# Front and layer 0 of a vision tower on eight cores: order of low and high parts, and the queues of the first loads

## The chip, the cores and the metric

One Trainium2 chip, all of its 8 cores. Each core computes one image of the batch on its own; the cores exchange nothing. The metric is the device time in microseconds of the slowest core. The kernel before takes 191.89 us (median of 3 runs, 191.62 to 193.89). The engines are named as in the profile: PE is TensorE, DVE is VectorE, ACT is ScalarE, POOL is GpSimd, SP is SyncE, which issues DMAs.

## The reference

An image is cut into 64 patches of 768 values, embedded in 192 columns, and two class rows are put ahead: 66 rows. Then a complex-valued attention (12 heads of 16) on the normalized rows, and four transformer layers with a relative position bias, 12 heads of 64, and a feed-forward of 768. Layers 1 and 3 add eight experts, two chosen for each row.

```python
    h = _L0_tok_ref(x, L0_tok_W, L0_tok_b, L0_tok_positions, L0_tok_cls_embedding)
    h = jnp.concatenate([jnp.broadcast_to(cls_tok, (h.shape[0], 1, h.shape[2])), h], axis=1)
    h = h + _L0_attn_ref(_layernorm(h, axis=-1), L0_attn_Wqr, L0_attn_Wqi, L0_attn_Wkr, L0_attn_Wki, L0_attn_Wv)
...
        sr = (jnp.einsum('bhqd,bhkd->bhqk', qr, kr) + jnp.einsum('bhqd,bhkd->bhqk', qi, ki)) * scale
        si = (jnp.einsum('bhqd,bhkd->bhqk', qi, kr) - jnp.einsum('bhqd,bhkd->bhqk', qr, ki)) * scale
        scores = jnp.sqrt(sr * sr + si * si)
        probs = jax.nn.softmax(scores, axis=-1)
...
        for i in range(L):
            nx = t5_layer_norm(h, ln1[i])
            q = (nx @ attn_q[i]).reshape(b, s, H, DK)
...
            scores = jnp.einsum('bqhd,bkhd->bhqk', q, k) + bias
            attn = jax.nn.softmax(scores, axis=-1)
...
            h = h + ctx @ attn_o[i]
            nx = t5_layer_norm(h, ln2[i])
            y = jax.nn.relu(nx @ ffn_wi[i]) @ ffn_wo[i]
            if i in MOE_LAYERS:
                y = y + moe_ffn(nx.reshape(-1, d), gate_w[mi], moe_w1[mi], moe_w2[mi]).reshape(b, s, d)
                mi += 1
            h = h + y
        return t5_layer_norm(h, ln_f)
```

## The kernel before

The weights of the four layers are 56 blocks of 128 x 1152 floats (576 KB each). Four of them, the output projections (o_raw), are used as they are. The other 52, called matrices here and numbered m = 0, 1, 2 ... in the order in which they are used (layer 0: qk0 = 0, qk1 = 1, v = 2, w1 = 3, w2 = 4; layer 1: 5, 6, 7, then its feed-forward and experts from 8 to 25), are each split into a **high part** (a copy rounded to fp32r, by ScalarE, `high_parts`) and a **low part** (the block minus its high part, `low_parts`, by VectorE or GpSimd, as the set `LOW_BY_POOL` says). TensorE then multiplies with both. A matrix lands in one of eight raw buffers, m % 8; buffers 6 and 7 are the tiles `tokw` and `wc_sb`, which first hold the patch weights and the weights of the complex attention. Its split lies in one of ten split buffers. So matrix m + 8 is only loaded once the low part of m is done.

Every engine runs a program written out by hand, in order; semaphores join them. How many high and low parts stand at each place of a program is given by tables: `HIGHS` (five places in each layer, on ScalarE), `POOL_LOWS` (three places, on GpSimd) and `DVE_LOWS` (one place, on VectorE). Each entry is the number up to which the parts are done there; the parts of the front are literals in the code.

SyncE issues all DMAs in one queue: the patches, the patch weights in three parts of 192 KB, buckets, rows, `wcomplex` (768 KB), features, and then the weight blocks. After the third block it waits for the position bias columns, stores them to DRAM (`bias_rows`), waits for that store, and loads them back spread over the rows (`bias`, L333 to L335), and only then goes on with the weights.

The front is a chain over all engines: patch product (PE), norm (DVE, POOL's `rstd_ln`), the complex queries and keys (`q_tok` by ACT at L747, `k_tok` by DVE), their transposes and products, square, root and softmax (`csq`, `mag`, `prob`), the context and `sq`, `h` on DVE (L1008, L1009), a second norm, whose `rstd` POOL ends at L384, and the transposes `x_transposes`. From these ScalarE makes `xT_hi` (in `x_main`) and VectorE the tail and `xT_lo` (in `x_tail`), the operands of layer 0. Layer 0's projections then need `q_tok` (DVE, L1022) and `k_tok` (ACT), one for each half. Where TensorE would wait, `warmth(n, where)` puts n matmuls of 128 x 512 on a tile of zeros.

Of the kernel before, what the change touches and what calls it, by code (L numbers as in the profile page):

```python
# [106 lines left out]
def vit_tower(nc, weights, patches, tok_w, rows, wcomplex, buckets, features, out):  # L107
    with ExitStack() as ctx:
# [298 lines left out]
        @block.tensor
        def _(pe):
# [73 lines left out]
            warmth(6, big[0])  # L482
            pe.wait_ge(in_bias, 16)
            mm(tp[1][0:H, 0:BIAS_COLS], rel_sb[:, :], oneh_sb[:, :], True, True).then_inc(bias_full, 1)
            warmth(2, big[0])
# [697 lines left out]
```

## Time and profile before

| what | value |
|---|---|
| median of 3 runs | 191.89 us (191.62 to 193.89) |
| the profiled execution | 192.59 us; span of its slowest core 191.0 us |
| spans of its eight cores | 186.5 to 191.0 us |
| busy on the slowest core | PE 174.4 (91%), POOL 121.4 (64%), ACT 116.3 (61%), DVE 107.5 (56%) |
| DMA | 35.36 MB, mean 185 GB/s |

The time of an execution is that of its slowest core plus what lies around its span, here 192.59 - 191.0 = 1.59 us. Times in the rows below are microseconds from the start of a core's span. In a timeline the text in brackets is how long the engine was idle before the row, and what ended that.

### The profile page before, as it was taken

To read this page: it belongs to the slowest core of one execution; us is meant where nothing else is said; L and a number is where in the kernel's file an instruction comes from. 1 tells how busy PE (TensorE), PEld (TensorE's weight loads), DVE (VectorE), ACT (ScalarE), POOL (GpSimd) and SP (SyncE) were. 2 spreads that over 40 slices of the span, in tenths; PEclk is the share of its full clock that TensorE was granted. 3 is DMA by queue.
4 is the path that set the end of the run, shared out by engine and by line. 5 is a ranking of instruction groups with operands and counts; after the bars stand their busy time and mean duration, and the time that the engine had idled before them with its cause. 6 is when DMAs were issued, how large, how long until landed. Compare 5 with 4: busy or idle time off the path is not lost.

```text
span 191.0 us, 4662 instructions; the slowest of 8 cores (186.5 to 191.0 us)
## 1 busy us (share of the span) xinstructions
PE 174.4 (91%) x1489; PEld 120.9 (63%) x1489; DVE 107.5 (56%) x256; ACT 116.3 (61%) x190; POOL 121.4 (64%) x84
## 2 busy tenths in 40 slices
PE   5895997799989989999999999898999999999990
PEld 1532563476656766677788967665576668778890
DVE  0134973236333273889999723632327389999562
ACT  3017975456767666599765746676567469993200
POOL 5010135950899955079999949599895408999601
PEclk9999696589999999999999999999999999999999
DMA  4993999993176574308999997635846330820000
GB/s 102 247 293 111 202 299 329 320 362 140 20 225 179 197 219 145 137 5 236 282 291 331 338 353 254 219 109 196 233 153 237 127 125 10 258 106 3 0 3 11
DMA packets 9979, 35.36 MB, mean 185 GB/s; under 512 B 1973, under 2 KB 2595, under 8 KB 9957
## 3 DMA queue, kind: packets, MB, share of 16 engines
q1 hardware_dynamic: 9957, 35.07, 59.0%
q8 instruction: 13, 0.21, 0.4%
q14 instruction: 9, 0.07, 0.1%
HBM read 35.01 MB, written 0.06 MB: 184 GB/s over the span
## 4 chain that ended last, share of the span: by engine, by line
PE 65%; DMA 12%; issue 5%; POOL 5%; SPq 4%; DVE 3%; ACT 3%; POOLq 0%; ACTq 0%; DVEq 0%
PE big L410 46%; PE sc L410 10%; PE tp L473 7%; DMA tokw<-weights 7%; DMA bias_rows<-bias_cols 5%; POOL split L281 4%; SPq L329 2%; ACT v_tok L747 1%; DVE rc L928 1%; DVE inv_diag L1030 1%; SPq L307 1%; ACT hid L858 1%; POOL rstd L350 1%; PE tp L468 0%; PE tp L410 0%
## 5 line engine op out<-in xcount | busy, mean ns | idle before, releaser
L281 POOL TENSOR_TENSOR split<-raw,split 128x1152 fp32r<-128x1152 f32 x27 | 81.2, 3032 | 10.2 <-DVE cw L947 6.0
L744 ACT ACTIVATE split<-raw 128x1152 fp32r<-128x1152 f32 x40 | 45.1, 1162 | 5.4 <-DMA raw<-weights 5.4
L410 PE MATMUL big<-split,xT_hi 128*66 128x384 f32 (+1 forms) x192 | 36.6, 364 | 2.7 <-ACT xT_hi L747 2.7
L281 DVE TENSOR_TENSOR split<-raw,split 128x1152 fp32r<-128x1152 f32 x13 | 26.2, 2024 | 2.2 <-POOL rstd L350 1.0
L410 PEld LDWEIGHTS big<-split,xT_hi 128*66 128x66 f32 (+1 forms) x192 | 16.6, 140 | 16.9 <-issue 14.2
L410 PE MATMUL big<-split,hidT_hi 128*66 128x192 f32 x240 | 25.4, 255 | 0.8 <-ACT hidT_hi L744 0.8
L410 PEld LDWEIGHTS big<-split,hidT_hi 128*66 128x66 f32 x240 | 21.7, 137 | 5.0 <-issue 4.8
L281 POOL TENSOR_TENSOR split<-wc_sb,split 128x1152 fp32r<-128x1152 f32 x6 | 18.2, 3032 | 8.1 <-DVE cw L947 6.1
L410 PE MATMUL big<-split,xT_lo 128*66 128x384 f32 (+1 forms) x96 | 21.3, 347 | 0.0
L410 PE MATMUL big<-warm 128*128 128x512 bf16 x56 | 18.5, 461 | 1.7 <-POOL warm L352 1.7
L858 ACT ACTIVATE hid<-big,rstd 66x384 f32<-66x384 f32 x20 | 10.7, 577 | 11.1 <-PE big L410 8.7
L410 PE MATMUL big<-split,hidT_lo 128*66 128x192 f32 x120 | 14.0, 252 | 0.0
L1064 DVE CAST hidT_hi<-tp 128x198 fp32r<-128x198 f32 x36 | 11.3, 355 | 4.3 <-PE tp L473 3.9
L924 DVE TENSOR_TENSOR hidT_lo<-tp,hidT_hi 128x198 fp32r<-128x198 f32 x40 | 12.5, 353 | 2.0 <-ACT hidT_hi L744 2.0
L1022 DVE TENSOR_SCALAR q_tok<-big,rstd 66x384 f32<-66x384 f32 x8 | 4.9, 613 | 15.1 <-PE big L410 15.1
L281 POOL TENSOR_TENSOR split<-tokw,split 128x1152 fp32r<-128x1152 f32 x3 | 8.0, 2651 | 7.5 <-DVE inv_diag L1030 7.5
L473 PE MATMUL tp<-ident,hid 66*128 66x66 f32 x120 | 11.3, 228 | 0.8 <-ACT hid L858 0.8
L349 POOL TENSOR_SCALAR rstd<-ms 66x1 f32<-66x1 f32 x9 | 1.9, 215 | 15.6 <-ACT sq L778 15.3
L410 PEld LDWEIGHTS big<-split,hidT_lo 128*66 128x66 f32 x120 | 11.7, 137 | 0.0
L410 PE MATMUL sc<-split,xT_hi 128*66 128x384 f32 (+1 forms) x64 | 11.7, 352 | 0.0
L473 PEld LDWEIGHTS tp<-ident,hid 66*128 66x128 f32 x120 | 9.6, 142 | 3.1 <-issue 2.9
L410 PEld LDWEIGHTS big<-split,xT_lo 128*66 128x66 f32 (+1 forms) x96 | 9.6, 140 | 2.6
(157 smaller groups left out, 272.4 us busy)
## 6 DMA issues: line engine op xcount, KB each, us to landing
raw<-weights SPq DMA_DIRECT2D x40, 576.0 KB, 5.8
tokw<-weights SPq DMA_DIRECT2D x6, 576.0 KB, 4.3
wc_sb<-weights SPq DMA_DIRECT2D x6, 576.0 KB, 4.9
o_raw<-weights SPq DMA_DIRECT2D x4, 576.0 KB, 9.0
wc_sb<-wcomplex SPq DMA_DIRECT2D x1, 768.0 KB, 7.0
tokw<-tok_w SPq DMA_DIRECT2D x3, 192.0 KB, 4.5
bias<-bias_rows SPq DMA_DIRECT2D x1, 204.2 KB
patch_sb<-patches SPq DMA_DIRECT2D x1, 198.0 KB, 2.7
```

What stands on the lines that cost most here:

```text
L281: engine.tensor_tensor(w[:, 1, :], raw[m % RAW_SLOTS][:, 0:SLOT], w[:, 0, :].bitcast(F32), ALU.subtract).then_inc(lo_ready[parity], 1)
L307: sp.dma_start(tokw_sb[:, ks, :], tok_w[:, ks, :]).then_inc(in_tok[part], 16)
L329: sp.dma_start(raw[m % RAW_SLOTS][:, 0:SLOT], weights[at]).then_inc(w_loaded[m % RAW_SLOTS], 16)
L350: return nc.gpsimd.tensor_tensor(dst, dst, exponent[:, :], ALU.pow)
L410: return nc.tensor.matmul(out_ap, lhsT, rhs, start=first, stop=last, **kw)
L473: last = nc.tensor.transpose(bank_ap[:, n * S:(n + 1) * S], src[:, j * 128:(j + 1) * 128], ident[0:S, 0:S])
L744: return nc.scalar.activation(dst, src, ACT.Copy)
L747: return nc.scalar.activation(dst, src, ACT.Identity, scale=scalar)
L858: nc.scalar.activation(hid[n % 2][:, b * HALF:(b + 1) * HALF], hid_banks(e)[b][0:S, 0:HALF], ACT.Gelu if e else ACT.Relu, scale=rstd[:, k: ...
L924: return nc.vector.tensor_tensor(dst, whole, hi.bitcast(F32), ALU.subtract)
L1022: nc.vector.tensor_scalar(tok["q"][:, half * HALF:(half + 1) * HALF], big[2 * half][0:S, 0:HALF], rstd[:, k:k + 1], None, ALU.mult).then_i ...
L1064: nc.vector.tensor_copy(hi[:, part_of[part], :], tiles(tp[part])).then_inc(hTd_ready, 1)
```

## The change

No product is added or removed but for warm-up matmuls. The edits are these:

- The first loads: ScalarE issues two of the three parts of the patch weights and `wcomplex`; SyncE keeps the rest, in another order.
- The bias columns' product stands behind the patch product, and ScalarE copies its result instead of VectorE. The bias's low part goes from GpSimd to VectorE, behind the complex softmax.
- High parts in the front: one instead of two ahead of the complex `q_tok`, and matrices 2 to 5 instead of 3 to 6 ahead of layer 0's `xT_hi`; matrix 6 follows behind it. In layers 1 to 3 most high parts stand one place later.
- Low parts: VectorE does one instead of two ahead of `mag`, matrix 2 between the second norm and layer 0's `q_tok`, and takes over matrices 6 and 13. GpSimd does two instead of three ahead of layer 0's diagonal and one instead of two behind it, and then waits for matrix 6.
- The scaling of `h` by the second norm goes from VectorE to ScalarE.
- Warm-up matmuls: more in the front (16 become 26 ahead of the probabilities, 5 become 9 ahead of layer 0's transposes), fewer from layer 1 on. The clearing of their tile goes from GpSimd to VectorE.
- The last norm: the epsilon is added by a 193rd column, and GpSimd does one operation less.

```diff
-LOW_BY_POOL = {m for m in range(len(SPLITS)) if 3 <= m < 14 or 27 < m < 40 or m % 2 and m > 14}
-
-POOL_LOWS = ((6, 8, 10), (13, 14, 14), (32, 34, 36), (39, 40, 40))
-DVE_LOWS = (3, 15, 28, 41)
-HIGHS = ((8, 9, 11, 12, 14), (15, 16, 18, 18), (32, 33, 35, 36, 38), (39, 40, 42, 42))
+LOW_BY_POOL = {m for m in range(len(SPLITS)) if 3 <= m < 13 and m != 6 or 27 < m < 40 or m % 2 and m > 14}
+
+POOL_LOWS = ((5, 6, 9), (12, 13, 13), (32, 34, 36), (39, 40, 40))
+DVE_LOWS = (7, 14, 28, 41)
+HIGHS = ((8, 9, 11, 12, 13), (14, 15, 17, 18), (32, 33, 35, 36, 37), (38, 39, 41, 42))
...
-            for part in range(3):
-                ks = slice(part * PATCH_K // 3, (part + 1) * PATCH_K // 3)
-                sp.dma_start(tokw_sb[:, ks, :], tok_w[:, ks, :]).then_inc(in_tok[part], 16)
-                if part == 0:
-                    sp.dma_start(buckets_sb[:, :], buckets).then_inc(in_bias, 16)
+            ks = slice(PATCH_K // 3, 2 * PATCH_K // 3)
+            sp.dma_start(tokw_sb[:, ks, :], tok_w[:, ks, :]).then_inc(in_tok[1], 16)
             sp.dma_start(rows_sb[:, :, :], rows).then_inc(in_rows, 16)
-            sp.dma_start(wc_sb[:, :], wcomplex).then_inc(in_cx, 16)
+            sp.dma_start(buckets_sb[:, :], buckets).then_inc(in_bias, 16)
...
             pool.wait_ge(bias_loaded, 16)
-            done(nc.gpsimd.tensor_copy(bias_split[:, 0], bias[:, :]))
-            pool.wait_ge(pT_ready, 2)
-            nc.gpsimd.tensor_tensor(bias_split[:, 1], bias[:, :], bias_split[:, 0].bitcast(F32), ALU.subtract).then_inc(bias_ready, 1)
+            pool.wait_ge(sub_ready, 2)
+            nc.gpsimd.tensor_copy(bias_split[:, 0], bias[:, :]).then_inc(bias_hi_ready, 1)
...
                     else:
+                        if layer == 0:
+                            pool.wait_ge(*low_done(6))
                         split_at = low_parts(nc.gpsimd, pool, 1, split_at, POOL_LOWS[layer][2])
...
+            pool.wait_ge(xt_full, 2 * k)
+            nc.gpsimd.memset(h_pad[:, D:D + 1], float(D * EPS_RMS) ** 0.5).then_inc(eps_ready, 1)
             pool.wait_ge(ms_ready, k - 1)
-            inverse_root(rstd[:, k:k + 1], ms[:, k:k + 1], EPS_RMS).then_inc(rstd_ready, 1)
+            nc.gpsimd.tensor_tensor(rstd[:, k:k + 1], ms[:, k:k + 1], exponent[:, :], ALU.pow).then_inc(rstd_ready, 1)
...
             pe.wait_ge(v_ready, 1)
-            warmth(5, big[3])
+            warmth(6, big[3])
+            pe.wait_ge(csq_ready, 2)
+            warmth(4, big[3])
             pe.wait_ge(csq_ready, 4)
...
                 if layer == 0:
-                    warmth(4, big[0])
+                    warmth(7, big[0])
                     pe.wait_ge(cvar_ready, 2)
-                    warmth(1, big[0])
+                    warmth(2, big[0])
                 else:
-                    warmth(4 if layer - 1 in MOE_LAYERS else 2, big[0])
+                    warmth(2, big[0])
...
+            for part in (0, 2):
+                ks = slice(part * PATCH_K // 3, (part + 1) * PATCH_K // 3)
+                act.dma_start(tokw_sb[:, ks, :], tok_w[:, ks, :]).then_inc(in_tok[part], 16)
+            act.dma_start(wc_sb[:, :], wcomplex).then_inc(in_cx, 16)
...
-            split_at = high_parts(0, 2)
+            split_at = high_parts(0, 1)
...
-            split_at = high_parts(split_at, 7)
+            split_at = high_parts(split_at, 6)
...
                 x_main(k)
                 if layer:
                     mean_square(k)
+                else:
+                    act.wait_ge(rstd_ready, 2)
+                    act.wait_ge(xt_full, 4)
+                    scaled(h[:, :], h[:, :], rstd_ln[:, 1:2]).then_inc(h_scaled, 1)
...
-            split_at = low_parts(nc.vector, dve, 0, split_at, 3)
+            split_at = low_parts(nc.vector, dve, 0, split_at, 2)
+            dve.wait_ge(bias_hi_ready, 1)
+            nc.vector.tensor_tensor(bias_split[:, 1], bias[:, :], bias_split[:, 0].bitcast(F32), ALU.subtract).then_inc(bias_ready, 1)
...
                 x_tail(k)
+                dve.wait_ge(rstd_ready, k + 2)
                 if layer == 0:
-                    dve.wait_ge(rstd_ready, 2)
-                    done(nc.vector.tensor_scalar(h[:, :], h[:, :], rstd_ln[:, 1:2], None, ALU.mult))
-                dve.wait_ge(rstd_ready, k + 2)
+                    split_at = low_parts(nc.vector, dve, 0, split_at, 3)
```

What this does to three places of the programs follows; the names' numbers are those of the buffers.

ScalarE, from the transposed probabilities (probT) of the complex attention to the high part of matrix 7 (in wc_sb), before:

```order
L744 ACTIVATE probT<-tp1 66x396
L744 ACTIVATE split3<-raw3 128x1152
L744 ACTIVATE split4<-raw4 128x1152
L744 ACTIVATE split5<-raw5 128x1152
L744 ACTIVATE split6<-tokw 128x1152
L747 ACTIVATE xT_hi<-tp0,feat_sb 128x66
L744 ACTIVATE split7<-wc_sb 128x1152
```

The same stretch on ScalarE now:

```order
L747 ACTIVATE probT<-tp1 66x396
L747 ACTIVATE split2<-raw2 128x1152
L747 ACTIVATE split3<-raw3 128x1152
L747 ACTIVATE split4<-raw4 128x1152
L747 ACTIVATE split5<-raw5 128x1152
L750 ACTIVATE xT_hi<-tp0,feat_sb 128x66
L750 ACTIVATE h_pad<-h_pad,rstd_ln 66x192
L747 ACTIVATE split6<-tokw 128x1152
L747 ACTIVATE split7<-wc_sb 128x1152
```

Matrix 2 has come in ahead of xT_hi, matrix 6 (in tokw) has gone behind it, and the scaling of h stands between.

TensorE, from the score products of the complex attention (sc01, big01) to layer 0's transposes of h_pad, before:

```order
L410 MATMUL big01<-kT2,qkT 66x132 x6
L410 MATMUL big3<-warm 128x512 x16
L478 MATMUL tp0<-ident,prob 66x66 x6
L478 MATMUL tp1<-ident,prob 66x66 x6
L410 MATMUL big3<-warm 128x512
L410 MATMUL big2<-v_tok,probT 66x16 x12
L410 MATMUL big01<-warm 128x512 x2
L410 MATMUL sc01<-bias_split,flip_r 66x198 x4
L410 MATMUL big01<-warm 128x512 x5
L466 MATMUL tp0<-ident,h_pad 128x66
```

The same stretch on TensorE now:

```order
L411 MATMUL big01<-kT2,qkT 66x132 x6
L411 MATMUL big3<-warm 128x512 x26
L479 MATMUL tp0<-ident,prob 66x66 x6
L479 MATMUL tp1<-ident,prob 66x66 x6
L411 MATMUL big3<-warm 128x512 x2
L411 MATMUL big2<-v_tok,probT 66x16 x12
L411 MATMUL big01<-warm 128x512 x2
L411 MATMUL sc01<-bias_split,flip_r 66x198 x4
L411 MATMUL big01<-warm 128x512 x9
L467 MATMUL tp0<-ident,h_pad 128x66
```

Only the counts of the warm-ups have moved: 16 to 26, 1 to 2, and 5 to 9.

VectorE in layer 1's experts, from the expert weights (cw) to the second low part, before:

```order
L947 TENSOR_TENSOR cw<-cw1,cw2 66x8
L1064 CAST hidT_hi0<-tp0 128x198
L1064 CAST hidT_hi0<-tp1 128x198
L924 TENSOR_TENSOR hidT_lo0<-tp0,hidT_hi0 128x198
L924 TENSOR_TENSOR hidT_lo0<-tp1,hidT_hi0 128x198
L281 TENSOR_TENSOR split6<-raw0,split6 128x1152
```

The same stretch on VectorE now:

```order
L959 TENSOR_TENSOR cw<-cw1,cw2 66x8
L283 TENSOR_TENSOR split4<-tokw,split4 128x1152
L1078 CAST hidT_hi0<-tp0 128x198
L1078 CAST hidT_hi0<-tp1 128x198
L936 TENSOR_TENSOR hidT_lo0<-tp0,hidT_hi0 128x198
L936 TENSOR_TENSOR hidT_lo0<-tp1,hidT_hi0 128x198
L283 TENSOR_TENSOR split6<-raw0,split6 128x1152
```

The low part of matrix 14 (from tokw into split4) has come in ahead of the transposed parts of the first expert.

## Rows read from the trace of the kernel before

**Rows 1.** The cores: span and mean granted clock of three of the eight

```profile
core 0: 191.0 us, clock 0.962
...
core 6: 186.5 us, clock 0.986
core 7: 190.9 us, clock 0.980
```

**Rows 2.** Timelines, cores 0, 6, 7: start, length, engine, line, tiles, idle before

```profile
38.06 0.61 DVE L1022 TENSOR_SCALAR q_tok<-big,rstd 66x384 f32<-66x384 f32 x1 [2.31 <-PE big L410]
...
34.33 0.61 DVE L1022 TENSOR_SCALAR q_tok<-big,rstd 66x384 f32<-66x384 f32 x1 [1.34 <-PE big L410]
...
37.84 0.61 DVE L1022 TENSOR_SCALAR q_tok<-big,rstd 66x384 f32<-66x384 f32 x1 [1.24 <-PE big L410]
```

**Rows 3.** Chain of waits, core 0, in order: start us, length us, what

```profile
4.70 0.65 SPq L329
...
6.89 10.38 DMA bias_rows<-bias_cols
...
34.20 0.31 ACT xT_hi L747
```

**Rows 4.** Timeline, core 0: high parts on ScalarE, and the transpose that xT_hi reads

```profile
30.59 1.16 ACT L744 ACTIVATE split<-raw 128x1152 fp32r<-128x1152 f32 x1 [0.71 <-DMA raw<-weights]
30.90 0.32 PE L466 MATMUL tp<-ident,h_pad 66*128 66x66 f32 x1
...
33.13 1.16 ACT L744 ACTIVATE split<-tokw 128x1152 fp32r<-128x1152 f32 x1 [1.37 <-DMA tokw<-weights]
...
34.55 1.17 ACT L744 ACTIVATE split<-wc_sb 128x1152 fp32r<-128x1152 f32 x1
```

**Rows 5.** Timeline, core 7: the high part of matrix 7

```profile
35.92 1.17 ACT L744 ACTIVATE split<-wc_sb 128x1152 fp32r<-128x1152 f32 x1 [0.73 <-DMA wc_sb<-weights]
```

**Rows 6.** Windows, core 0: busy by engine, granted clock, DMA share, GB/s

```profile
34.00:38.00 4.00, 3.36 (x13) 1.85 (x14) 1.14 (x3) 1.67 (x3) 4.00 (x2) 0.50 1.00 318
```

**Rows 7.** Timeline, core 0: the complex attention's q_tok, warm-ups, transposes

```profile
16.82 0.56 ACT L747 ACTIVATE q_tok<-big,rstd_ln 66x384 f32<-66x384 f32 x1
...
20.57 4.75 PE L410 MATMUL big<-warm 128*128 128x512 bf16 x16
...
25.16 0.86 PE L478 MATMUL tp<-ident,prob 66*66 66x66 f32 x12
```

**Rows 8.** Timeline, core 0: end of the front on VectorE and POOL

```profile
28.39 0.35 DVE L1008 TENSOR_TENSOR sq<-big,rc 66x192 f32<-66x192 f32 x1 [0.17 <-DVE rc L929]
...
32.87 0.19 POOL L384 TENSOR_TENSOR rstd<-rstd,rstd_ln 66x1 f32<-66x1 f32 x1
```

**Rows 9.** Timeline, core 0: low parts on VectorE, without and with POOL's beside them

```profile
18.47 2.62 DVE L281 TENSOR_TENSOR split<-raw,split 128x1152 fp32r<-128x1152 f32 x2
...
83.58 2.85 DVE L281 TENSOR_TENSOR split<-raw,split 128x1152 fp32r<-128x1152 f32 x1
```

**Rows 10.** Timeline, core 0: POOL in layer 0's feed-forward

```profile
50.98 2.65 POOL L281 TENSOR_TENSOR split<-wc_sb,split 128x1152 fp32r<-128x1152 f32 x1
...
53.72 0.22 POOL L349 TENSOR_SCALAR rstd<-ms 66x1 f32<-66x1 f32 x1
```

**Rows 11.** Timeline, core 0: first expert layer, VectorE and TensorE

```profile
82.49 0.64 DVE L1064 CAST hidT_hi<-tp 128x198 fp32r<-128x198 f32 x2 [0.17 <-DVE cw L947]
...
85.56 0.54 PE L473 MATMUL tp<-ident,hid 66*128 66x66 f32 x6
```

**Rows 12.** Timeline, core 0: layer 2's first norm

```profile
111.26 0.60 DVE L959 SCALAR_TENSOR_TENSOR h_pad<-big,cw,h_pad 66x128 f32<-66x128 f32 x2 [1.76 <-PE big L410]
111.89 0.22 PE L466 MATMUL tp<-ident,h_pad 66*128 66x66 f32 x1
```

**Rows 13.** Timeline, core 0: the last norm on POOL

```profile
187.64 0.21 POOL L349 TENSOR_SCALAR rstd<-ms 66x1 f32<-66x1 f32 x1 [7.93 <-ACT sq L778]
188.00 0.56 POOL L350 TENSOR_TENSOR rstd<-rstd,exponent 66x1 f32<-66x1 f32 x1
```

More of the change, by code:

```diff
@@ L152, in vit_tower @@
         xT_hi, xT_lo = sb("xT_hi", [128, 2, S], F32R), sb("xT_lo", [128, 2, S], F32R)
-        sq = sb("sq", [S, D])
+        sq, sq_eps = sb("sq", [S, D]), sb("sq_eps", [S, D + 1])
         stats, mv = sb("stats", [S, 2, 6]), sb("mv", [S, 2, 2])
@@ L195, in vit_tower @@
         hi_ready, lo_ready = sem("hi_ready"), [sem("lo_by_dve"), sem("lo_by_pool")]
+        bias_hi_ready, h_scaled = sem("bias_hi_ready"), sem("h_scaled")
+        eps_ready = sem("eps_ready")
         gate_hi_ready, gate_lo_ready = sem("gate_hi_ready"), sem("gate_lo_ready")
@@ L350, in inverse_root @@
                 return nc.gpsimd.tensor_tensor(dst, dst, exponent[:, :], ALU.pow)
-            nc.gpsimd.memset(warm[:, :], 0.0).then_inc(warm_ready, 1)
             nc.gpsimd.memset(exponent[:, :], -0.5)
@@ L481, in _ @@
             pe.wait_ge(warm_ready, 1)
[L482 to L485, printed above, removed]
+            warmth(12, big[0])
             for k in range(PATCH_K):
@@ L492, in _ @@
             last.then_inc(emb_full, 1)
+            pe.wait_ge(in_bias, 16)
+            mm(tp[1][0:H, 0:BIAS_COLS], rel_sb[:, :], oneh_sb[:, :], True, True).then_inc(bias_full, 1)
             warmth(6, big[0])
@@ L507, in _ @@
             mm(big[3][0:S, 0:D], x0T[0:TAIL, 1, :], wc_sb[0:TAIL, WC_MAIN + 2 * D:WC_MAIN + 3 * D], False, True).then_inc(c_full, 1)
+            warmth(2, sc[0])
             pe.wait_ge(qa_ready, 1)
@@ L532, in _ @@
             pe.wait_ge(root_ready, 2)
+            warmth(4, big[3])
+            pe.wait_ge(sub_ready, 1)
+            warmth(4, big[3])
+            pe.wait_ge(sub_ready, 2)
             warmth(2, big[3])
-            pe.wait_ge(sub_ready, 1)
-            warmth(2, big[3])
-            pe.wait_ge(sub_ready, 2)
-            warmth(1, big[3])
             for g in range(2):
@@ L541, in _ @@
                 probs_T(g)
-            warmth(1, big[3])
+            warmth(2, big[3])
             for g in range(2):
@@ L626, in _ @@
                 if layer == 0:
-                    warmth(4, big[0])
+                    warmth(7, big[0])
                     pe.wait_ge(cvar_ready, 2)
-                    warmth(1, big[0])
+                    warmth(2, big[0])
                 else:
-                    warmth(4 if layer - 1 in MOE_LAYERS else 2, big[0])
+                    warmth(2, big[0])
                 x_transposes(k, h_pad)
-                warmth(2, big[0])
+                warmth(1 if layer else 2, big[0])
                 qk_full = (proj_full["q"], proj_full["k"])
@@ L660, in _ @@
                 k = ln_no(layer, 2)
-                warmth(3, sc[1])
+                warmth(1 if layer else 3, sc[1])
                 x_transposes(k, h_pad)
-                warmth(2, sc[1])
+                warmth(1 if layer else 2, sc[1])
                 def dense_rows_out():
@@ L668, in dense_rows_out @@
                     firsts, seconds = range(KT // 2), range(KT // 2, KT)
-                    warmth(3, sc[0])
+                    warmth(2 if layer else 3, sc[0])
                     pe.wait_ge(hid_a_ready, hid_a_count(layer, 0))
@@ L872, in _ @@
                         split_at = high_parts(split_at, min(ahead(layer, e), LAST_HIGHS[MOE_LAYERS.index(layer)]))
-            mean_square(NORMS - 1)
+            act.wait_ge(eps_ready, 1)
+            act.wait_ge(*residual_done(NORMS - 1))
+            nc.scalar.activation(sq_eps[:, :], h_pad[:, 0:D + 1], ACT.Square, scale=float(D) ** -0.5,
+                                 accum_out=ms[:, NORMS - 1:NORMS]).then_inc(ms_ready, 1)
         @block.vector
@@ L966, in add_block @@
                 dve.wait_ge(acc_done, n + 1)
-            bias_columns()
+            nc.vector.memset(warm[:, :], 0.0).then_inc(warm_ready, 1)
             dve.wait_ge(in_rows, 16)
@@ L1038, in _ @@
                 dve.wait_ge(o_full, layer + 1)
+                dve.wait_ge(h_scaled, 1)
                 rows_for(ln_no(layer, 2), h_pad, o_added, lambda out, cols, twice: nc.vector.tensor_tensor(
```

9 lines of the change are left out of this document (4 added, 5 removed).

## The prediction

> **What bounds the kernel now.** I read the spans of the eight cores first [rows 1]. They differ by 4.5 us, so the question is where. For each core I then looked up the start of VectorE's first q_tok, the scaling of the first half of layer 0's queries, and subtracted it from the span [rows 2]: 191.0 - 38.06 = 152.9 on core 0, 190.9 - 37.84 = 153.1 on core 7, 186.5 - 34.33 = 152.2 on core 6. What follows that point takes the same time everywhere, except for some 0.8 us. What lies ahead of it differs by 3.7 us. So the front decides the time, and the slowest core's front at that.
>
> The chain of waits on core 0 [rows 3] shows the front's structure. SyncE issues the first raw weight block at 4.70, stores the bias columns at 6.89, and must wait 10.38 us until that store has landed, because it is queued behind the weights. Only then does it issue any more weights. On ScalarE [rows 4] the consequence is read as idle time with a DMA as its ender: the high parts of matrices 5, 6 and 7 start at 30.59, 33.13 and 34.55, the first two of them 0.71 and 1.37 us after ScalarE was free. In its program xT_hi, the first operand of layer 0, stands behind matrix 6, so it came at 34.20 [rows 3], though the transpose that it reads ran at 30.90 and had ended by 31.22. On core 7 matrix 7 itself was waited for and began at 35.92 [rows 5].
>
> In 34 to 38 us core 0's granted clock is 0.50 [rows 6], the lower of the two levels (1.2 GHz). I read the 0.8 us by which cores 0 and 7 have a longer rest as this: core 6 has the highest mean clock of the three [rows 1].
>
> **The change, part by part.** *xT_hi moves ahead of matrix 6.* On core 0 it then waits for matrix 5 alone: 30.59 + 1.16 = 31.75 [rows 4], 2.4 us before its present 34.20. But what stood ahead of it now stands behind it, and k_tok, the partner of q_tok that TensorE needs for the same transposes, comes after both: ScalarE does xT_hi (0.31, [rows 3]), the scaling of h that VectorE gives up (an estimate of as much), matrix 6 (1.16) and matrix 7 (1.17). So k_tok cannot start before 31.75 + 0.31 + 0.31 + 1.16 + 1.17 = 34.7, nor before matrix 7 has landed and been copied: 34.55 + 1.17 = 35.7 on core 0, 35.92 + 1.17 = 37.1 on core 7 [rows 4, 5]. The second is the later, so the stream of weights sets the term.
>
> *The stream.* SyncE issues five loads instead of eight ahead of the first weights. The eight fill the time from about 1.1 to 4.70, 0.45 us each, so raw blocks are issued up to 1.4 us sooner than 4.70 [rows 3]; ScalarE issues the other three from an otherwise idle start. The bytes are the same, however, and SyncE's wait for the bias store stays. The store itself is issued later (after the patch product, near 10.6), still behind the third weight block. Bounds: 0 if the bytes set the landing, 1.4 if issue does. I take 0.4, near the bytes' end. Behind the row stands a rule of the Trainium skill, "DMA: Bandwidth & Descriptors" (section Issuing engines are not separate DMA queues): loads started by different engines share the same DMA engines, and a second issuer saves only issue time. By that rule the gain would be near 0 and the sum 0.4 us higher. One load may come later by the change: wcomplex now moves beside the weight blocks instead of ahead of them. I cost that at nothing, since the complex q_tok has the time of one high part to give (next item).
>
> *One high part fewer ahead of the complex attention.* ScalarE did matrix 1 before q_tok at 16.82 [rows 7]; now it does so after the key transposes. That gives up to 1.16 us. TensorE takes it back: 26 warm-up matmuls stand where 16 filled 4.75 us without a gap up to the transposes of the probabilities at 25.16 [rows 7]. 512 columns at 2.4 GHz are 0.21 us, so 26 need 5.5 us even at the upper level. Begun 1.16 before 20.57, they let the transposes start at 24.95, 0.2 sooner than now. By that much VectorE's sq comes before its 28.39, and POOL's last rstd of the front before its end at 32.87 + 0.19 = 33.06 [rows 8]. I count 0.2 us.
>
> *The low part of matrix 2 goes between that rstd and q_tok.* Alone a low part takes VectorE 2.62 / 2 = 1.31 us, beside one of POOL's up to 2.85 [rows 9]. POOL starts one at the same instant. With 2.0, q_tok starts at 33.06 - 0.2 + 0.1 + 2.0 = 35.0 (34.3 to 35.8): earlier than k_tok on the slow cores, so it costs nothing there, but no core gets below it. A rule bears on this: the Trainium skill, "SBUF — State Buffer" (section Who interferes with whom), says that of two such operations the later is blocked for the other's whole length. By it VectorE would begin after POOL's 2.65 us [rows 10], q_tok would start at 33.06 - 0.2 + 0.1 + 2.65 + 1.31 = 36.9 on every core, and the sum would be 0.2 higher. The longest such row, 2.85, doesn't reach the 3.96 that this asks for, so I keep 2.0.
>
> *The layer 0 feed-forward.* POOL's two low parts after the diagonal ran past the sum of squares: the rstd could only start at 53.72, at the end of a low part of 2.65 us that began at 50.98 [rows 10]. One of them goes, the rstd comes up to 1.1 us sooner; but VectorE takes matrix 6 (1.31) ahead of its half of hid. The first half gains, the second doesn't. I take 0.25 (0 to 1.1).
>
> *The first expert layer.* Matrices move down the row, and VectorE gets one low part more, after the expert weights, in front of the transposed parts that began at 82.49 and took 1.09 us until 83.58 [rows 9, 11]. TensorE's next transposes at 85.56 need them: 2.0 us of slack. With 1.31 to 2.85 for the low part the stall is 0 to 0.9; I take 0.5. VectorE is full from there on and doesn't catch up.
>
> *The rest.* Fewer warm-ups ahead of norm transposes: at layer 2's first norm four become two; VectorE's write starts at 111.26 and the transpose at 111.89 [rows 12]. The first half of that write (0.30 of 0.60) is needed anyway, so at most 0.3 is free; I take 0.2 in all, as the other places hide them behind the same write. The last norm loses one POOL operation, 187.64 to 188.00 = 0.36 [rows 13].
>
> **Sum.** On the slowest core (core 7's stream) k_tok starts at 35.92 - 0.4 + 1.17 = 36.7. With a full clock the rest is 152.2, less 0.25, 0.2 and 0.36, plus 0.5: 151.9. Span 188.6, against 191.0. The profiled execution took 192.59, 1.59 more than its span, so 190.2, or 2.4 us less. The median of the runs is 191.89; the same step gives **189.5**.
>
> **Rivals.** *The front collapses to its lower limit.* If the stream resumes a full 1.4 us sooner, k_tok on core 7 starts at 35.7, and cores like core 0 meet q_tok's limit, 35.0. With no stall in the expert layer the rest is 151.4, the span 186.4 to 187.1, the time 187.3 to 188.0. For it: three issues saved. Against: ScalarE waits on DMAs, not on issues.
>
> *Nothing gained.* The stream stays, the clock stays low in layer 0 because TensorE still idles before xT_hi, and VectorE stalls the experts by 0.9. Then k_tok is at 37.1, the rest 152.2 + 0.8 - 0.8 + 0.9 = 153.1, the span 190.2, the time about 191.1.
>
> *The warm-ups become the bound.* It ends slower. If TensorE is at the lower level at the end of the score products, as core 0's is now, the 26 run at 0.43 us each: 11.2 us from 19.4, so the probabilities' transposes start at 30.6, 5.4 later than 25.16 [rows 7]. Then sq comes at 33.8, the rstd at 38.5, q_tok at 40.5, with the cold rest of 152.9 a span of 193.4, a time of 194.3 by the median. It decides once about 15 of the 26 run at 0.43, as the front then loses more than the 2.9 us it has. Against it: the idle stretch ahead of these products shrinks, since q_tok is earlier and two warm-ups are put there.
>
> **Chances.** Forecast 0.52, lower limit 0.23, nothing gained 0.17, warm-ups 0.08. About 2% (3.8 us) is what a measurement of this kernel can tell from no change, so faster means below 188.05. The lower limit gives most of that, and a few hundredths come from the forecast's early end: 0.26. Slower by over 2% needs the warm-up case and a lost clock later, 0.04. The rest, 0.70, is within 2%. The range takes in the lower limit and the case of no gain with both bounds: 187.2 to 191.9.
>
> **What would show it.** Right: the transposes of the probabilities near 25, xT_hi on ScalarE ahead of both tokw and wc_sb copies and before 33, k_tok the last of the pair, the slowest core's q_tok or k_tok near 36.7, and a rest of about 151.9. Wrong: SyncE past the bias store before 16 (the stream is freer than I think), the 26 warm-ups spaced 0.43 (the third rival), or VectorE's low part before q_tok over 2.9 us.

## The result, and the profile after

The changed kernel takes 199.87 us (median, 198.35 to 200.21). The kernel before, run beside it, took 192.5 us (191.62 to 193.89): a ratio of 1.038, 95% interval 1.0296 to 1.0463. It is slower by 7.4 us. Predicted were 189.5 us and a range of 187.2 to 191.9. Medians here are over all runs, ratios over those in the faster of two states in which a program on all eight cores runs, so a median and a ratio can differ.

The cores of the profiled execution, which took 199.54 us (against [rows 1]):

```profile
core 0: 192.6 us, clock 0.978
...
core 2: 197.9 us, clock 0.944
...
core 7: 197.1 us, clock 0.952
```

The slowest core is now core 2, 6.9 us longer than core 0 was before. The timeline of the changed kernel on core 0, at the place of [rows 2], [rows 4] and [rows 8]:

```profile
31.57 0.32 ACT L750 ACTIVATE xT_hi<-tp,feat_sb 128x66 fp32r<-128x66 f32 x1 [0.83 <-PE tp L467]
...
33.60 0.19 POOL L381 TENSOR_TENSOR rstd<-rstd,rstd_ln 66x1 f32<-66x1 f32 x1
33.74 6.34 POOL L283 TENSOR_TENSOR split<-raw,split 128x1152 fp32r<-128x1152 f32 x2
...
33.96 3.63 DVE L283 TENSOR_TENSOR split<-raw,split 128x1152 fp32r<-128x1152 f32 x1 [1.48 <-POOL rstd L381]
34.84 0.56 ACT L750 ACTIVATE k_tok<-big,rstd 66x384 f32<-66x384 f32 x1
37.51 0.60 DVE L1035 TENSOR_SCALAR q_tok<-big,rstd 66x384 f32<-66x384 f32 x1
...
38.26 0.56 PE L474 MATMUL tp<-ident,q_tok 66*128 66x66 f32 x3 [3.48 <-DVE q_tok L1035]
```

xT_hi comes at 31.57 instead of 34.20 and k_tok at 34.84 instead of 38.08: so far the change does what it says. But VectorE's low part of matrix 2, begun 0.22 us after POOL's first, takes 3.63 us (3.62 to 3.64 on all eight cores), q_tok waits for it until 37.51, and TensorE stands idle for 3.48 us (3.15 to 3.51 on the eight cores). On core 2 the same row begins at 35.51, and the chain of waits prints most of it as "issue", time in which the profile shows nothing that VectorE waits for:

```profile
35.51 0.06 DVE split L283
35.57 3.49 issue
39.06 0.61 DVE q_tok L1035
```

What follows is read from the windows of core 2 (busy by engine, then the granted clock):

```profile
34.00:38.00 4.00, 2.33 (x15) 1.15 (x13) 2.51 (x2) 2.58 (x4) 3.63 (x5) 1.00 0.72 270
38.00:42.00 4.00, 2.19 (x14) 1.50 (x16) 1.67 (x2) 1.20 (x2) 3.63 (x1) 0.64 0.25 44
42.00:46.00 4.00, 4.00 (x32) 3.44 (x28) 1.18 (x2) 1.44 (x3) 0.00 (x0) 0.50 0.99 379
...
50.00:54.00 4.00, 4.00 (x41) 2.99 (x40) 1.45 (x5) 2.64 (x6) 2.52 (x1) 0.50 0.00 0
```

After the idle stretch the clock is 0.50, the level of 1.2 GHz, for the rest of layer 0's attention, although TensorE is busy in all of it. That attention ends with the residual add, VectorE's first write of h_pad from the output projection. On core 2 now, and on core 0 before, it is this row:

```profile
57.27 0.48 DVE L1054 TENSOR_TENSOR h_pad<-big,h_pad 66x128 f32<-66x128 f32 x2 [2.93 <-PE big L411]
...
51.08 0.49 DVE L1040 TENSOR_TENSOR h_pad<-big,h_pad 66x128 f32<-66x128 f32 x2 [1.64 <-PE big L410]
```

From q_tok to the residual add core 2 needs 57.3 - 39.1 = 18.2 us; core 0 before needed 51.1 - 38.1 = 13.0. So of the 6.9 us, 39.06 - 38.06 = 1.0 lies ahead of q_tok, 5.2 in this stretch, and (197.9 - 57.3) - (191.0 - 51.1) = 0.7 behind it. The stretch takes 13.2 to 18.3 us on the eight cores, after nearly the same idle time: on core 4 the clock is back at 1.00 from 42 us on, on core 2 it is 0.50 until 54. The slowest core is one on which it stayed low longest; what decides how long is not shown.

### The profile page after: what moved, and what is told of

The parts are those of the page before. It is cut to its first block, busy times and chain, and to the rows that moved or that the text cites. A ratio compares the mean times of both kernels' runs of the same rounds, so it can differ in the third digit from the quotient of the medians.

```text
span 197.9 us, 4671 instructions; the slowest of 8 cores (192.3 to 197.9 us)
## 1 busy us (share of the span) xinstructions
PE 177.0 (89%) x1485; PEld 123.9 (63%) x1495; DVE 113.7 (57%) x258; ACT 117.0 (59%) x192; POOL 116.9 (59%) x80
## 4 chain that ended last, share of the span: by engine, by line
PE 65%; issue 9%; DVE 8%; POOL 7%; DMA 4%; ACT 3%; SPq 1%; POOLq 0%; DVEq 0%; ACTq 0%
PE big L411 45%; PE sc L411 10%; PE tp L474 7%; POOL split L283 4%; DMA buckets_sb<-buckets 4%; DVE rc L940 1%; POOL rstd L349 1%; DVE inv_diag L1043 1%; POOL bias_split L374 1%; PE tp L479 1%; ACT v_tok L750 1%; DVE split L283 1%; DVE mag L1002 1%; DVE q_tok L1035 1%; PE tp L411 1%
## 5 line engine op out<-in xcount | busy, mean ns | idle before, releaser
L283 POOL TENSOR_TENSOR split<-raw,split 128x1152 fp32r<-128x1152 f32 x26 | 79.7, 3084 | 20.0 <-DVE inv_diag L1043 14.0
L283 DVE TENSOR_TENSOR split<-raw,split 128x1152 fp32r<-128x1152 f32 x14 | 30.0, 2140 | 4.9 <-POOL rstd L349 2.2
L283 POOL TENSOR_TENSOR split<-wc_sb,split 128x1152 fp32r<-128x1152 f32 x6 | 19.4, 3232 | 11.9 <-DVE cw L959 6.1
L411 PE MATMUL big<-warm 128*128 128x512 bf16 x65 | 19.1, 426 | 3.0 <-DVE warm L981 1.9
L411 PEld LDWEIGHTS big<-warm 128*128 128x128 bf16 x70 | 6.7, 107 | 10.1 <-issue 5.9
L1035 DVE TENSOR_SCALAR q_tok<-big,rstd 66x384 f32<-66x384 f32 x8 | 4.9, 612 | 13.5 <-PE big L411 11.6
L747 ACT ACTIVATE qkT<-tp 128x396 f32<-128x396 f32 (+1 forms) x9 | 4.4, 484 | 11.2 <-PE tp L474 11.2
```

The costliest lines, as they stand in the source:

```text
L283: engine.tensor_tensor(w[:, 1, :], raw[m % RAW_SLOTS][:, 0:SLOT], w[:, 0, :].bitcast(F32), ALU.subtract).then_inc(lo_ready[parity], 1)
L411: return nc.tensor.matmul(out_ap, lhsT, rhs, start=first, stop=last, **kw)
L747: return nc.scalar.activation(dst, src, ACT.Copy)
L1035: nc.vector.tensor_scalar(tok["q"][:, half * HALF:(half + 1) * HALF], big[2 * half][0:S, 0:HALF], rstd[:, k:k + 1], None, ALU.mult).then_i ...
```

## The experiments

**Theory A:** the low part of matrix 2, shut out by POOL's (called the lock below), delays q_tok, TensorE idles, and its clock falls. **Rivals:** the loss is in the other moved parts (theory B), that is, in the front's loads and bias columns (C) or in the moved tables in layers 0 to 2 (D).

### One edit taken out, or put in alone

e1: the low part of matrix 2 on POOL.

```diff
-LOW_BY_POOL = {... if 3 <= m < 13 and m != 6 ...}
+LOW_BY_POOL = {... if 2 <= m < 13 and m != 6 ...}
-                if layer == 0:
-                    split_at = low_parts(nc.vector, dve, 0, split_at, 3)
```

> The changed kernel, but the low part of matrix 2 goes to POOL, as the first of three there, instead of to VectorE between the rstd and q_tok. Theory A (that low part, blocked beside POOL's, is what the time went into: q_tok late, TensorE idle, then a clock of 0.50 in layer 0): q_tok starts 0.2 to 0.5 us behind POOL's rstd, at 33.9 to 34.4 on core 0 and below 36 on every core, TensorE's wait for q_tok is below 1 us, the clock in layer 0 stays at 1.00, q_tok to the residual add is 12.0 to 12.7 on all cores, and the time is 189 to 191.5. Theory B (the loss is in the other moved parts: bias columns, feed-forward, experts, the loads): q_tok comes earlier but the rest keeps its 155 to 159, time 196 to 199.

e2: the kernel before with that low part moved, and nothing else.

```diff
-            split_at = low_parts(nc.vector, dve, 0, split_at, 3)
...
                 dve.wait_ge(rstd_ready, k + 2)
+                if layer == 0:
+                    split_at = low_parts(nc.vector, dve, 0, split_at, 3)
```

> The kernel before, with one edit of the change alone: VectorE's low part of matrix 2 moves from behind the subtractions of the complex attention to between the rstd and q_tok. Theory A with the lock: the low part takes 3.4 to 3.9 us there as well (POOL starts its own at the same instant), but here xT_hi and matrix 7 come late anyhow (34.2 and 36 to 37), so only 0 to 1.5 us of it reaches the path: time 191.5 to 194.5. Theory B: the low part costs 1.3 to 2.0, and the time is that of before or 0.5 to 1 lower, since the sum of squares comes 1.3 earlier: 190.5 to 192.

e3: POOL waits for it.

```diff
                     if which == 1:
+                        if layer == 0:
+                            pool.wait_ge(*low_done(2))
                         split_at = low_parts(nc.gpsimd, pool, 1, split_at, POOL_LOWS[layer][0])
```

> The changed kernel, but POOL waits for VectorE's low part of matrix 2 before its own low parts of layer 0. Theory A with the lock: the low part of matrix 2 takes 1.3 us instead of 3.63, q_tok starts at 35.2 to 35.6 on core 0 and below 37 on all, TensorE idles about 1 us there instead of 3.5, and the time is 190 to 193, 1 to 1.5 above that with the low part on POOL. If the low part is long for another reason (its data, the slot it writes, the DMA queues' writes), it stays above 2.5 us and the time stays at 197 to 200.

e4: warm-ups in the gap.

```diff
                 rows_main(k, big[2:4], seconds)
+                if layer == 0:
+                    warmth(12, tp[1])
                 qk_transposes(0)
```

> The changed kernel with 12 warm-up matmuls more, between the queries' second main products and the transposes that wait for q_tok, so that TensorE has work while VectorE's low part runs; nothing else moves. Theory A in two steps (delay of q_tok, then the clock): the low part still takes 3.6 and q_tok starts at 37.3 to 39.2, but the granted clock stays at 1.00 through layer 0, q_tok to the residual add is 12.0 to 13.0 on every core instead of 13.2 to 18.3, and the time is 192 to 194.5. If the clock is a mere companion, the rest stays at 155 to 159 and the time at 197 to 200; if the warm-ups delay the transposes themselves, the time is above 200.

| kernel | median us | ratio to before, 95% interval |
|---|---|---|
| changed | 199.87 | 1.038 (1.0296 to 1.0463) |
| e1, low part on POOL | 192.55 | 0.9976 (0.993 to 1.0022) |
| e2, before with the move alone | 198.75 | 1.0284 (1.0157 to 1.041) |
| e3, POOL waits | 191.72 | 0.9962 (0.9919 to 1.0006) |
| e4, warm-ups in the gap | 195.1 | 1.0116 (1.0025 to 1.0206) |

Taking the one low part out of the way gives back the whole loss (e1, e3), and putting it alone into the kernel before makes most of it (e2: 2.8% of 3.8%). e1 and e4 came out 1.0 and 0.6 us above the ranges expected for them: in e1 TensorE waits for k_tok on five cores (0.23 to 0.92 us), and q_tok to the residual add takes 12.4 to 13.8. e3 shows why the low part was long. Its timeline on core 0:

```profile
33.99 1.36 DVE L283 TENSOR_TENSOR split<-raw,split 128x1152 fp32r<-128x1152 f32 x1 [1.48 <-POOL rstd L381]
...
35.27 0.61 DVE L1037 TENSOR_SCALAR q_tok<-big,rstd 66x384 f32<-66x384 f32 x1
...
35.56 5.24 POOL L283 TENSOR_TENSOR split<-raw,split 128x1152 fp32r<-128x1152 f32 x2 [1.74 <-DVE split L283]
36.02 0.38 PE L476 MATMUL tp<-ident,q_tok 66*128 66x66 f32 x3 [1.22 <-DVE q_tok L1037]
```

The same operation on the same data takes 1.36 us when POOL starts behind it: the other 2.27 us were POOL's. Whichever starts second is the one that waits. Later in e3, on core 0, POOL starts 0.03 us behind VectorE, and it is POOL's low part that takes 3.86 instead of 2.65:

```profile
79.32 1.36 DVE L283 TENSOR_TENSOR split<-tokw,split 128x1152 fp32r<-128x1152 f32 x1 [0.17 <-DVE cw L961]
79.35 3.86 POOL L283 TENSOR_TENSOR split<-wc_sb,split 128x1152 fp32r<-128x1152 f32 x1 [6.03 <-DVE cw L961]
```

e4 separates the delay from the clock. The low part still takes 3.63, q_tok still starts late, but TensorE idles 0.88 us instead of 3.48, and the clock holds. Timeline and windows of core 1:

```profile
35.96 3.63 DVE L283 TENSOR_TENSOR split<-raw,split 128x1152 fp32r<-128x1152 f32 x1 [1.49 <-POOL rstd L381]
...
36.62 2.76 PE L411 MATMUL tp<-warm 128*128 128x512 bf16 x12
39.51 0.60 DVE L1037 TENSOR_SCALAR q_tok<-big,rstd 66x384 f32<-66x384 f32 x1
...
40.26 0.38 PE L474 MATMUL tp<-ident,q_tok 66*128 66x66 f32 x3 [0.88 <-DVE q_tok L1037]
```

```profile
38.00:42.00 4.00, 3.12 (x33) 1.78 (x31) 2.15 (x3) 1.08 (x2) 4.00 (x2) 1.00 0.23 47
42.00:46.00 4.00, 4.00 (x47) 2.98 (x43) 2.06 (x4) 2.12 (x5) 0.09 (x1) 1.00 0.98 354
```

From q_tok to the residual add takes 12.2 us on all eight cores, with the same late q_tok. So the clock is worth 199.87 - 195.1 = 4.8 us, and the delay 195.1 - 191.72 = 3.4, together the 8.2 between the changed kernel and e3. Of the 3.4 the longer low part explains 2.27; the rest is within what e4's interval leaves open. Not every wait costs the clock: e3's 1.22 us ahead of the same transposes left it at 1.00.

e2 missed its number (191.5 to 194.5 were expected): I had counted on xT_hi being late there. The low part stands behind it in VectorE's program, so on core 0 it started only at 35.68, still beside POOL's low parts, and q_tok came at 39.07 instead of 38.06. TensorE idles 1.2 to 4.3 us for it on the eight cores, and q_tok to the residual add takes 13.2 to 18.4. Timeline of e2, core 0:

```profile
32.66 8.98 POOL L281 TENSOR_TENSOR split<-raw,split 128x1152 fp32r<-128x1152 f32 x3
...
35.68 3.47 DVE L281 TENSOR_TENSOR split<-raw,split 128x1152 fp32r<-128x1152 f32 x1 [0.24 <-DVE h_pad L1017]
...
39.82 0.57 PE L473 MATMUL tp<-ident,q_tok 66*128 66x66 f32 x3 [1.18 <-DVE q_tok L1023]
```

### The front

With e3 the q_tok of core 1 is still 36.79, that of core 7 is 34.97. The changed kernel's bias product waits 0.9 to 2.5 us for the buckets, now fourth on SyncE, and the transposes of x_pad, the embedded rows, stand behind it. e5 puts the buckets second, e8 puts all loads back on SyncE, e11 deals the loads in the kernel before, and e9 leaves the loads and moves warm-ups.

e5, on top of e3 (and the bias product back ahead of the patch product, with 8 instead of 12 warm-ups ahead of that):

```diff
             sp.dma_start(patch_sb[:, :, :], patches).then_inc(in_tok[0], 16)
+            sp.dma_start(buckets_sb[:, :], buckets).then_inc(in_bias, 16)
...
             sp.dma_start(rows_sb[:, :, :], rows).then_inc(in_rows, 16)
-            sp.dma_start(buckets_sb[:, :], buckets).then_inc(in_bias, 16)
```

> The kernel in which POOL waits for VectorE's low part, with one edit more: the buckets load stands second on SyncE's queue again instead of fifth, and the bias product ahead of the patch product; the other loads stay on two queues. Theory C (the change's gain in the front was lost because the buckets landed 8.2 us after their issue, so TensorE waits 1.8 to 2.3 us for them in front of the transposes of x_pad): the bias product is done by 7, x_pad is transposed near 10.5 to 11.5 instead of 12.4 to 13.4, no core shows a clock of 0.50 at 12 to 14 us, the complex q_tok is 1 to 2 us earlier, VectorE's sq at 27.5 to 28.5 on all cores instead of 28.9 to 30.7, and the time is 189.5 to 191. If the stream of weights sets layer 0's start anyway, sq comes earlier but q_tok stays at 35 to 36.5, and the time is that without the edit, 191 to 192.

Missed: 193.47 us, 1.0039 (0.9999 to 1.0079), about 0.8% slower than e3, with intervals that just touch. The buckets came, and a part of the token weights, now third on SyncE, came late instead: TensorE waits for it on every core, 0.5 to 4.6 us (in e3 on one of eight, 0.4 us). Timeline of e5, core 7:

```profile
4.85 0.59 PE L413 MATMUL tp<-buckets_sb 32*12 32x131 f32 x2 [0.26 <-DMA buckets_sb<-buckets]
...
12.27 2.80 PE L413 MATMUL big<-tokw,patch_sb 128*66 128x192 f32 x8 [4.58 <-DMA tokw<-tok_w]
```

e8, on top of e3 with the bias product as in e5: SyncE issues all first loads in the order of before, ScalarE none.

> The kernel in which POOL waits for VectorE's low part, with all first loads on SyncE's queue in the order of before, buckets third, and the bias product ahead of the patch product. It differs from the run with the buckets early only in that ScalarE issues none. If a second issuing engine saves only issue time: SyncE's first raw weight block is issued 1 to 1.4 us later, near 4.7, but the copies of the weights on ScalarE come at most 0.5 us later, and the time is within 0.5 us of the run with the buckets early, or 0.5 below it if wcomplex lands sooner ahead of the weights. If the second queue moves more bytes in the same time, that run is 1 to 2 us faster than this.

192.71 us is the median of four runs that lie far apart (190.83 to 203.66), without an interval; the profiled one took 191.67, that of e3 191.11. So no difference from e3 can be told, and it lies further below e5 (192.43 to 194.89) than expected. The first weight block is issued at 4.7 to 4.8 instead of 3.3 to 3.5, no core waits over 1.0 us for token weights, and q_tok lies at 34.4 to 36.6, as in e3 (35.0 to 36.8). Dealing the loads gained nothing that reaches q_tok.

e11, the kernel before (with the buckets second, as in e5, and not fourth, as in the change):

```diff
+            sp.dma_start(buckets_sb[:, :], buckets).then_inc(in_bias, 16)
-            for part in range(3):
...
-            sp.dma_start(wc_sb[:, :], wcomplex).then_inc(in_cx, 16)
...
+            for part in (0, 2):
+                ks = slice(part * PATCH_K // 3, (part + 1) * PATCH_K // 3)
+                act.dma_start(tokw_sb[:, ks, :], tok_w[:, ks, :]).then_inc(in_tok[part], 16)
+            act.dma_start(wc_sb[:, :], wcomplex).then_inc(in_cx, 16)
```

> The kernel before, with the dealing of the first loads to two queues alone: parts 0 and 2 of the token weights and wcomplex are issued by ScalarE, the buckets stand second on SyncE's queue, and nothing else moves. If a second issuing engine saves issue time and no more: SyncE's first raw block is issued at 3.4 instead of 4.7, xT_hi and k_tok come up to 0.5 us earlier, time 191.5 to 192.5. If the two queues share the bandwidth, so that the 768 KB of wcomplex and the raw weights take from the token weights: TensorE waits 1 to 4 us for a part of the token weights in the patch product, sq comes 1 to 3 us later than 28.4 to 29.2, and the time is 193 to 196.

The time is that of the first case, the waits those of the second: 192.29 us, 1.0005 (0.9984 to 1.0026). TensorE waits 0.6 to 2.8 us for token weights and sq comes at 29.1 to 30.7 instead of 28.4 to 29.2. q_tok comes at 35.2 to 38.4, against 34.3 to 38.1 before: on cores 1, 5 and 7 the chain of waits ahead of it still runs through ScalarE's copies of the weights, on the other five through the later front. The time does not change.

e9, on top of e3:

```diff
+            warmth(8, big[0])
             pe.wait_ge(in_bias, 16)
             mm(tp[1][0:H, 0:BIAS_COLS], rel_sb[:, :], oneh_sb[:, :], True, True).then_inc(bias_full, 1)
-            warmth(6, big[0])
```

> The kernel in which POOL waits for VectorE's low part, with the six warm-ups that stand between the bias product and the transposes of x_pad moved ahead of TensorE's wait for the buckets, and two more. Theory C2 (the buckets' late landing costs twice: TensorE idles 1.2 to 2.3 us for them, which on cores 1 and 4 brings a clock of 0.50 at 12 to 14 us, and then the six warm-ups stand on the path): the transposes of x_pad start 0.5 to 1 us earlier than 12.4 (core 0) and 13.4 (core 1), no core shows 0.50 at 12 to 14, q_tok is between 34.2 and 35.5 on all cores, and the time falls by 0.5 to 1.5 us to 190.2 to 191.2. If the weights' landing sets layer 0's start by now, the time stays at 191.7.

191.72 us, 0.9952 (0.9921 to 0.9984): of the twelve variants the one whose interval lies below 1, by half a per cent. The x_pad transposes start at 12.10 on core 1 instead of 13.42, the clock there is 1.00 at 12 to 14 us instead of 0.50, and q_tok lies at 34.5 to 35.6. Against e3 no gain in the time can be told, so the 0.5 to 1.5 us expected are not shown.

### The tables

e6, on top of e3: the tables of before from matrix 3 on (high parts and `LOW_BY_POOL` too).

```diff
-POOL_LOWS = ((5, 6, 9), (12, 13, 13), (32, 34, 36), (39, 40, 40))
-DVE_LOWS = (7, 14, 28, 41)
+POOL_LOWS = ((6, 8, 10), (13, 14, 14), (32, 34, 36), (39, 40, 40))
+DVE_LOWS = (3, 15, 28, 41)
...
-                        if layer == 0:
-                            pool.wait_ge(*low_done(6))
```

> The kernel in which POOL waits for VectorE's low part, with the table of low and high parts from matrix 3 on as before the change (matrix 6 and 13 low on POOL again, no wait of POOL for matrix 6). Theory D (the moved table loses about 1.2 us in layers 0 to 2): residual add of layer 0 to the one of layer 1's experts takes 60.2 us as before instead of 61.2, the wait of TensorE for a transposed part in the first expert layer falls to under 0.3 us, and the time is 190 to 191. If the table is neutral, the time is 191.5 to 192 and what is gained in the experts is given back in layer 0's feed-forward, 0.3 us.

The stretch of D, from layer 0's residual add to that of layer 1's experts, is as expected (59.8 us on core 0, 61.2 in e3), but the time, expected at 190 to 191, is 193.47, 1.0018 (0.9972 to 1.0064). The lock is back at another place: POOL's third low part ahead of the diagonal now meets VectorE's inv_diag, the diagonal matrix of the softmax's inverse sums. Timeline of e6, core 0, and the window behind it:

```profile
36.85 7.84 POOL L283 TENSOR_TENSOR split<-raw,split 128x1152 fp32r<-128x1152 f32 x3 [1.74 <-DVE split L283]
...
43.48 1.64 DVE L1043 TENSOR_TENSOR inv_diag<-ident,rc 66x396 f32<-66x396 f32 x1
...
45.27 0.66 PE L411 MATMUL sc<-inv_diag,ones 66*64 66x198 f32 x4 [0.86 <-DVE inv_diag L1043]
```

```profile
46.00:50.00 4.00, 4.00 (x34) 2.93 (x31) 1.28 (x3) 2.78 (x4) 3.24 (x2) 0.50 0.38 135
```

inv_diag takes 1.64 us instead of 0.57, TensorE idles 0.86, and at 46 to 50 its clock is 0.50. The same execution has the counter-case: on cores 1, 3 and 6 POOL's third low part is just done (inv_diag 0.57 to 0.61), the clock stays at 1.00, and q_tok to the residual add takes 13.3 to 13.5 us; on the other five it takes 14.6 to 15.8. So the changed table's two low parts instead of three avoid a meeting at this place. By the times alone, whose intervals overlap, e6 can't be told from e3.

e7: e5 and e6 together.

> Both edits together: POOL's wait, buckets early, table from matrix 3 on as before. If C and D hold and add, the time is 188.5 to 190.5 and the interval of its ratio to before lies below 1. If the stream of weights sets layer 0's start, 190 to 191, the same as with the table alone.

193.86 us, 1.0059 (1.0021 to 1.0096): the gains didn't add, as neither was there. With q_tok late by e5's wait, inv_diag takes 1.63 to 1.65 us on all eight cores.

e10 tries a third table on top of e9, and e12 mends it.

```diff
...
+LOW_BY_POOL = {m for m in range(len(SPLITS)) if 3 <= m < 14 and m != 6 or 27 < m < 40 or m % 2 and m > 14}
+POOL_LOWS = ((5, 6, 8), (10, 12, 14), (32, 34, 36), (39, 40, 40))
+DVE_LOWS = (7, 15, 28, 41)
...
```

> The same with a third table of low and high parts: in layer 0 two low parts of POOL ahead of the diagonal and matrix 6 on VectorE as in the change, one instead of two of POOL's behind VectorE's there, in layer 1 two instead of three ahead of the diagonal, and matrix 13 on POOL as before. Theory D (the changed table loses 1.4 us from layer 0's residual add to the end of layer 1: 0.4 in front of layer 1's q_tok behind a low part of POOL, 0.2 at the diagonal, 0.7 in the first expert layer): that stretch takes 59.8 to 60.2 us instead of 61.2, inv_diag of layer 1 takes 0.57 instead of 1.13 us, and the time is 1 to 1.4 us below that with the warm-ups moved alone, 189 to 190.2. If a later low part is now missing in the experts, TensorE waits there for a low part of POOL and the gain is lost.

Missed: 196.71 us, 1.0223 (1.0189 to 1.0257). The gains ahead of layer 1's second norm are there (15.6 instead of 16.2 us from layer 0's end to layer 1's residual add on core 0, against e9), and then VectorE's low part of matrix 14 takes 6.24 us. Timeline of e10, core 0:

```profile
73.11 5.22 POOL L283 TENSOR_TENSOR split<-raw,split 128x1152 fp32r<-128x1152 f32 x2
73.31 6.24 DVE L283 TENSOR_TENSOR split<-tokw,split 128x1152 fp32r<-128x1152 f32 x1 [1.64 <-POOL rstd L349]
...
79.61 0.60 DVE L1070 TENSOR_SCALAR hid<-big,rstd 66x384 f32<-66x384 f32 x1
```

VectorE came behind both of POOL's low parts here, and not between them as in the changed kernel (3.63).

e12:

```diff
-POOL_LOWS = ((5, 6, 8), (10, 12, 14), (32, 34, 36), (39, 40, 40))
+POOL_LOWS = ((5, 6, 8), (10, 12, 13), (32, 34, 36), (39, 40, 40))
-                        if layer == 0:
-                            pool.wait_ge(*low_done(6))
+                        if layer < 2:
+                            pool.wait_ge(*low_done((6, 14)[layer]))
```

> The kernel with the third table again, but in layer 1 POOL waits for VectorE's low part of matrix 14 before its own behind the second norm, and does one there instead of two. In the run of the third table VectorE's low part took 6.24 us there, as it began 0.2 us after the first of two low parts of POOL. Theory A (VectorE is shut out while POOL's low parts run back to back): the low part of matrix 14 takes 1.36 us, the half of hid behind it starts 4.1 to 4.3 us after the residual add instead of 9.6, the stretch from layer 0's residual add to layer 1's end takes 59.9 to 60.6 us instead of 61.2, and the time is 190.5 to 191.3, a ratio to before of 0.990 to 0.994. If the 5.5 us came from a weight that was late in that table, they stay, and the time is 196 to 197.

Missed again: 194.08 us, 1.0109 (1.006 to 1.0158). The low part is back at 1.36 us, the half of hid comes 4.7 us after the residual add, and the lock has moved on to an operation of one column, gsc, the difference of the two largest gate values. Timeline of e12, core 6:

```profile
74.77 2.66 POOL L283 TENSOR_TENSOR split<-raw,split 128x1152 fp32r<-128x1152 f32 x1 [1.74 <-DVE split L283]
75.14 0.16 DVE L948 MAX8 top<-lg 66x8 f32<-66x8 f32 x1
75.40 2.05 DVE L949 TENSOR_TENSOR gsc<-top 66x1 f32<-66x1 f32 x1
...
79.78 0.84 PE L476 MATMUL tp<-ident,hid 66*128 66x66 f32 x6 [2.13 <-ACT hid L873]
```

VectorE's gsc, with two inputs in SBUF, takes 2.05 us (0.16 in e9), while the MAX8 ahead of it, with one, takes its 0.16 beside the same low part. ScalarE's exponential and table load wait for gsc, and TensorE idles 2.13 us for the first expert. A table without such a meeting was not found here.

## Why the prediction was wrong

- **Right: xT_hi.** Forecast at 31.75, measured 31.57 on core 0, against 34.20 before. **Right in size: the warm-ups** (the probabilities' transposes forecast at 24.95, measured 24.77 on core 0), the last norm (0.36; from layer 3's hid to the end 36.8 instead of 37.2), and the expert stall (0.5; on core 0 33.8 instead of 33.2 us from VectorE's hid to the residual add).
- **Wrong, and the start of the loss: "With 2.0, q_tok starts at ... 35.0".** The term was taken between 1.31 and 2.85, the longest row of [rows 9]; it measured 3.63, beyond the 2.9 that the prediction named as a sign of being wrong. A row tells how long one meeting lasted, and that depends on when the other operation began; it is no upper bound. The row of 2.85 itself, at 83.58 on core 0 before, stood beside this one of POOL:

```profile
82.52 2.69 POOL L281 TENSOR_TENSOR split<-wc_sb,split 128x1152 fp32r<-128x1152 f32 x1 [6.06 <-DVE cw L947]
```

When VectorE began, POOL had 82.52 + 2.69 - 83.58 = 1.63 us to go, and with VectorE's own 1.31 that is 2.94, near the 2.85. So the row that was held against a whole wait was a whole wait begun late. The Trainium skill, "SBUF — State Buffer" (section Who interferes with whom), states the rule that the prediction set aside, that the later of the two is blocked while the other runs. These runs agree with it: 3.63 behind POOL, 1.36 ahead of it.

- **Wrong: "k_tok the last of the pair"**, and so "it costs nothing there". k_tok started at 34.53 to 36.10 on the eight cores, q_tok at 37.23 to 39.14, behind the low part.
- **Wrong: "With a full clock the rest is 152.2".** The prediction read 0.50 in [rows 6] and what idling had cost before, but didn't ask what the new wait would do to the clock. So even with q_tok at 36.9 its sum would have been 0.2 higher only. The rest measured 154.9 to 159.0 on the eight cores. TensorE's 3.48 us without work, and the clock after them, are the larger part of the loss: 4.8 of the 8.2 us between the changed kernel and e3.
- **Mis-sized or left out in the front.** The bias's low part on VectorE was not costed: VectorE waits 0.81 for POOL's copy and works 0.98, so sq came at 29.12 on core 0, 0.73 later than [rows 8] instead of 0.2 earlier. Nor were the late buckets: sq at 30.75 on core 1, 28.97 before. The stream's 0.4 measured more: SyncE was past the bias store at 16.47 instead of 17.33 on core 0, and core 7's copy of matrix 7 [rows 5] began at 34.02 instead of 35.92.
- **Mis-sized behind it.** Layer 0's feed-forward, forecast 0.25 shorter, takes 7.4 us instead of 7.3 on core 0 (7.1 in e3); layer 1's q_tok starts 3.7 us behind the residual add instead of 3.3, behind POOL's low part. With the lock taken away (e3) the rest is 187.9 - 35.27 = 152.6 on core 0, against 151.9 forecast, and the gain of 2.4 us is not there either: a ratio of 0.9962 (0.9919 to 1.0006).
- **The rivals.** The one that ended slower put the lost clock into the warm-ups of the front, which ran as forecast; the clock was lost in a gap of layer 0 that has no warm-ups.

## What to carry to other kernels

Before an operation of VectorE with two SBUF inputs is put on the path, look what POOL starts at the same instant; where both are released by one semaphore, let the path's go first and make POOL wait. Take from a row of such a meeting when each began, not only how long it lasted. Price a long wait of TensorE twice: its length, and the stretch behind it at half the clock. Cheap work in the gap (e4) gets back the second, not the first.
